# A four-layer graph network: the first gathers issued in the first stage, and layer 2's outer additions divided three to five instead of four to four

**Trace summary.** How to read it: one execution, slowest core, us unless ns; L and a number is a source line. 1 busy time by engine, 2 the same in 40 slices (tenths; PEclk the granted TensorE clock), 3 DMA queues, 4 the chain that set the end, 5 groups by cost and what they waited for, 6 DMA issues and landing times. The chain is left out here.

```text
span 4631.5 us, 90136 instructions
## 1 busy us (share of the span) xinstructions
PE 4354.0 (94%) x21114; PEld 3401.7 (73%) x21114; DVE 3952.0 (85%) x11900; ACT 2626.7 (57%) x6042; POOL 3208.7 (69%) x3920
## 2 busy tenths in 40 slices
PE   6999998659999999999996999999969999999998
PEld 3666665338888888888875888888746666788887
DVE  4677778989999999999984999999957777888887
ACT  1787777544555555555553777777731111255554
POOL 4555553867777777777745888888656666588887
PEclk8999998769999999999996999999989999999999
DMA  5977777983444444444445999999945555788885
GB/s 154 242 221 222 221 222 231 341 272 108 155 147 153 148 154 148 153 149 152 150 140 157 295 295 293 296 293 296 276 143 176 175 175 175 237 261 263 260 262 171
DMA packets 911650, 970.49 MB, mean 210 GB/s; under 512 B 104938, under 2 KB 867672, under 8 KB 911306
## 3 DMA queue, kind: packets, MB, share of 16 engines
q1 hardware_dynamic: 501268, 472.10, 34.0%
q10 hardware_dynamic: 327254, 315.21, 20.1%
q0 software_dynamic: 82784, 179.41, 13.3%
HBM read 654.95 MB, written 363.57 MB: 220 GB/s over the span
## 5 line engine op out<-in xcount | busy, mean ns | idle before, releaser
L607 POOL DMA_INDIRECT layer_xg<-in_x,edge_rows x392 | 386.1, 985 | 333.0 <-PE layer_t_ps L657 240.8
L955 POOL DMA_INDIRECT nodes_near_rows<-x_d,nodes_cur x392 | 417.5, 1065 | 237.0 <-POOL nodes_cur L950 168.9
L1697 POOL DMA_INDIRECT layer_xg<-x_d,edge_rows x392 | 377.0, 962 | 212.3 <-PE layer_x_ps L1772 136.4
L1263 POOL DMA_INDIRECT nodes_near_rows<-hh_d,source_row x392 | 394.9, 1007 | 124.3 <-issue 89.3
L1078 PE MATMUL nodes_h_ps<-w_h,nodes_x2T 128*128 128x272 f32 x1568 | 392.2, 393 | 8.1 <-ACT nodes_x2T L1155 8.1
L1847 ACT ACTIVATE layer_xT<-layer_x_ps 128x512 f32<-128x512 f32 x196 | 116.9, 597 | 496.6 <-PE layer_x_ps L1772 450.4
L1088 PE MATMUL nodes_hid_ps<-nodes_zT,w_a 128*128 128x256 f32 x1568 | 372.3, 380 | 0.7 <-issue 0.7
L672 PE MATMUL layer_kv_ps<-w_kv,layer_xT 128*128 128x512 f32 x784 | 371.8, 597 | 0.9 <-DVE layer_made L821 0.9
L1068 PE MATMUL nodes_out_ps<-w_b,nodes_hid 128*128 128x256 f32 x1568 | 371.1, 380 | 0.6 <-ACT nodes_hid L1147 0.5
L1787 PE MATMUL layer_kv_ps<-w_kv,layer_xT 128*128 128x512 f32 x784 | 370.7, 595 | 0.0
L970 POOL TENSOR_TENSOR nodes_x2b<-nodes_x,row_L_gnn_ln_b 128x512 f32<-128x512 f32 x196 | 263.9, 1347 | 148.1 <-DMA x_d<-nodes_x2b 141.6
(11 more groups left out here) (247 smaller groups left out, 12779.5 us busy)
## 6 DMA issues: line engine op xcount, KB each, us to landing
layer_msg<-msg_d SPq DMA_DIRECT2D x784, 132.0 KB, 3.3
nodes_xin<-x_d SPq DMA_DIRECT2D x392, 256.0 KB
hh_d<-nodes_hh ACTq DMA_DIRECT2D x196, 264.0 KB
x_d<-layer_y ACTq DMA_DIRECT2D x196, 256.0 KB
x_d<-nodes_x2b ACTq DMA_DIRECT2D x196, 256.0 KB
nodes_hin<-hh_d SPq DMA_DIRECT2D x196, 256.0 KB
x_d<-nodes_x ACTq DMA_DIRECT2D x196, 256.0 KB
layer_xin<-x_d SPq DMA_DIRECT2D x196, 256.0 KB
```

Source lines behind the costliest of these rows:

```text
L607: gp.indirect_dma_start(out=xg[:, c % 8, k, :], out_offset=None, in_=x, in_offset=bass.IndirectOffsetOnAxis(ap=edge_rows[:, c, k:k + 1], a ...
L955: gp.indirect_dma_start(out=near_rows[:, r, h, :], out_offset=None, in_=x1_d, in_offset=bass.IndirectOffsetOnAxis(ap=cur[:, r, h:h + 1], a ...
L1263: gp.indirect_dma_start(out=near_rows[:, u % NR, h, :], out_offset=None, in_=hh_d, in_offset=bass.IndirectOffsetOnAxis(ap=source_row[:, 2 ...
L1697: gp.indirect_dma_start(out=xg[:, c % 8, k, :], out_offset=None, in_=x3_d, in_offset=bass.IndirectOffsetOnAxis(ap=edge_rows[:, c, k:k + 1] ...
```

**Old kernel.**

| | before |
|---|---|
| time, median of 3 (lowest to highest) | 4630.44 us (4629.35 to 4638.15) |
| profiled execution: time, span | 4633.16 us, 4631.5 us |
| mean granted TensorE clock | 0.965 |
| busy: PE, DVE, ACT, POOL | 4354.0, 3952.0, 2626.7, 3208.7 us |
| within layer 2, 2700 to 2800 us: PE, DVE, ACT, POOL | 97.02, 95.63, 77.86, 86.78 us |
| there: DMA share, GB/s | 0.96, 295 |

**Computes.**

```python
def _L2_gnn_ref(x, edge_index, W, att_src, att_dst, bias, ln_w, ln_b):   # edges and self loops
    h = (x @ W).reshape(n, H, C)
    e = leaky_relu(a_src[src] + a_dst[dst])            # a_src, a_dst: products of h, 8 heads
    alpha = softmax of e over the edges of one dst
    out = segment_sum(h[src] * alpha[..., None], dst).reshape(n, H * C) + bias
    y = out + x
    return layernorm(y) * ln_w + ln_b

edge_index = stack([src, dst])                         # 50,000 nodes, 25,000 edges sorted by dst
x = layernorm(x + L0(x, Wq, Wk, Wv, src, dst))         # attention over edges, k[src] * q[dst]
x = layernorm(x + L1(x, edge_index, W1, b1, W2, b2))   # sum of neighbours, MLP
x = layernorm(x + L2(x, edge_index, W, att_src, att_dst, bias, ln_w, ln_b))
x = layernorm(x + L3(x, edge_index, edge_attr, Wq, bq, Wk, bk, Wv, bv, We, Ws, bs))
return x                                               # 50,000 x 256 f32
```

**Patch.** Three things. The gathers of the first two chunks of layer 0 are issued at the end of `prepare`, into a buffer that outlives it, and `prepare` no longer clears its semaphores at its end. In layer 2 the outer sum of every eighth unit (u % 8 = 7) moves from GpSimd to VectorE, and ScalarE waits for gathered rows once a group instead of at every unit. In layer 3 two bias loads are issued after the first gather has landed, and the third when the second half of the stage begins.

```diff
@@ buffers kept until layer 0 has ended
+    xg0 = for_layer0.enter_context(nc.sbuf_tensor("xg0", [P, 8, 2, D], F32))
+    used = []
+    src_in0, dst_in0 = ([nc.alloc_semaphore(f"{name}{k}") for k in range(8)] for name in ("src_in0_", "dst_in0_"))
+    used.extend(src_in0 + dst_in0)
+    AHEAD = 2
+
+    def gather_ends(gp, c):
+        for k, arrived in enumerate((src_in0, dst_in0)):
+            gp.indirect_dma_start(out=xg0[:, c % 8, k, :], out_offset=None, in_=a["x"],
+                                  in_offset=bass.IndirectOffsetOnAxis(ap=edge_rows[:, c, k:k + 1], axis=0))\
+              .then_inc(arrived[c % 8], 16)
@@ stage(body, tag, clear=False)
             body(sb, ps, sem, sems, nc.Block)
-            nc.clear_and_free_semaphores(used)
-            nc.all_engine_barrier()
+            if clear:
+                nc.clear_and_free_semaphores(used)
+                used.clear()
+                nc.all_engine_barrier()
@@ prepare, GpSimd, at its end
                 gp.sem_inc(iotas, 1)
+                gp.wait_ge(rows_ready, 2)
+                for c in range(AHEAD):
+                    gather_ends(gp, c)
@@ prepare, VectorE
-                nc.vector.tensor_copy(edge_rows[:, :, 0], ends_ps[0][:, 0:EC])
-                nc.vector.tensor_scalar(edge_rows[:, :, 1], dst_i[:, :], float(N - 1), None, ALU.min)
+                nc.vector.tensor_copy(edge_rows[:, :, 0], ends_ps[0][:, 0:EC]).then_inc(rows_ready, 1)
+                nc.vector.tensor_scalar(edge_rows[:, :, 1], dst_i[:, :], float(N - 1), None, ALU.min).then_inc(rows_ready, 1)
@@ layer0, GpSimd
-                for c in range(EC):
+                for c in range(AHEAD, EC):
...
-                    for k, arrived in enumerate((src_in, dst_in)):
-                        gp.indirect_dma_start(out=xg[:, c % 8, k, :], out_offset=None, in_=x,
-                                              in_offset=bass.IndirectOffsetOnAxis(ap=edge_rows[:, c, k:k + 1], axis=0))\
-                          .then_inc(arrived[c % 8], 16)
+                    gather_ends(gp, c)
@@ nodes2
+        def by_gpsimd(u):
+            return u % GU in (1, 3, 5)
+
+        def outer_ready(eng, u):
+            mine = sum(by_gpsimd(v) == by_gpsimd(u) for v in range(u + 1))
+            eng.wait_ge(outer_filled[int(by_gpsimd(u))], mine)
@@ nodes2, GpSimd
-                    if u is not None and u % 2:
+                    if u is not None and by_gpsimd(u):
@@ nodes2, SyncE, before the load of xin
-                            sp.wait_ge(outer_filled[u % 2], (u - XR) // 2 + 1)
+                            outer_ready(sp, u - XR)
@@ nodes2, TensorE, before the sums of a unit
-                        if u >= 4 and u % 2:
+                        if u >= 4 and by_gpsimd(u - 4):
                             pe.wait_ge(scaled_done, u - 3)
                         elif u >= 4:
-                            pe.wait_ge(outer_filled[0], (u - 4) // 2 + 1)
+                            outer_ready(pe, u - 4)
@@ nodes2, VectorE
-                        ve.wait_ge(outer_filled[u % 2], u // 2 + 1)
+                        outer_ready(ve, u)
...
-                        if u % 2 and u >= 4:
+                        if by_gpsimd(u) and u >= 4:
                             ve.wait_ge(outer_normed, u - 3)
-                        scaled = outer_rows[:, u % 4, :, :] if u % 2 else in_halves(agg[u % 4])
+                        scaled = outer_rows[:, u % 4, :, :] if by_gpsimd(u) else in_halves(agg[u % 4])
...
-                    if u is not None and u % 2 == 0:
+                    if u is not None and not by_gpsimd(u):
@@ nodes2, ScalarE, step of lag 3
-                        act.wait_ge(near_in[u % NR], u // NR * 32 + 32)
                         if u % GU == GU - 1 or u == UNITS - 1:
                             g, u0 = u // GU, u // GU * GU
+                            for v in range(u0, u + 1):
+                                act.wait_ge(near_in[v % NR], v // NR * 32 + 32)
@@ layer3, SyncE
-                sp.dma_start(root_bias[:, :], row(a["L3_gnn_bs"], D)).then_inc(root_bias_in, 16)
+                sp.dma_start(q_bias[:, :], row(a["L3_gnn_bq"], D)).then_inc(bias_in, 16)
+                sp.wait_ge(dst_in[0], 16)
                 for k, name in enumerate(("L3_gnn_bk", "L3_gnn_bv")):
                     sp.dma_start(kv_bias[:, k * D:(k + 1) * D], row(a[name], D)).then_inc(bias_in, 16)
-                sp.dma_start(q_bias[:, :], row(a["L3_gnn_bq"], D)).then_inc(bias_in, 16)
-                sp.wait_ge(dst_in[0], 16)
...
+                        if u == 0:
+                            sp.dma_start(root_bias[:, :], row(a["L3_gnn_bs"], D)).then_inc(root_bias_in, 16)
@@ the stages: layer0, nodes1, nodes2 and layer3 get clear=True, prepare doesn't
```

More of the change, by code:

```diff
@@ L192, in _build, with stage @@
     w0_q = for_layer0.enter_context(nc.sbuf_tensor("w0_q", [P, KC, D], F32))
-    def stage(body, tag):
-        used = []
+    xg0 = for_layer0.enter_context(nc.sbuf_tensor("xg0", [P, 8, 2, D], F32))
[8 more added lines that the diff above has]
+              .then_inc(arrived[c % 8], 16)
+    def stage(body, tag, clear=False):
         with ExitStack() as ctx:
@@ L276, in prepare @@
         cast, turned, counts_ready, folded = sem("cast"), sem("turned"), sem("counts_ready"), sem("folded")
-        first_cast, first_out, d, pl = sem("first_cast"), sem("first_out"), sem("d"), sem("pl")
+        first_cast, first_out, d, pl, rows_ready = sem("first_cast"), sem("first_out"), sem("d"), sem("pl"), sem("rows_ready")
         with block() as blk:
@@ L541, in layer0 @@
         src_f = sb("src_f", [P, TILES])
-        xg = sb("xg", [P, 8, 2, D])
         xT = sb("xT", [P, 2, 2, KC, P])
@@ L557, in layer0 @@
         agg = [ps(f"agg{k}", 2) for k in range(2)]
-        src_in, dst_in = sems("src_in", 8), sems("dst_in", 8)
         turned, copied, q_done, kv_done, q_copied = sem("turned"), sem("copied"), sem("q_done"), sem("kv_done"), sem("q_copied")
@@ L650, in body @@
                             r = c % 8
-                            pe.wait_ge(src_in[r], c // 8 * 16 + 16)
-                            pe.wait_ge(dst_in[r], c // 8 * 16 + 16)
+                            pe.wait_ge(src_in0[r], c // 8 * 16 + 16)
+                            pe.wait_ge(dst_in0[r], c // 8 * 16 + 16)
                             if c >= 1:
@@ L657, in body @@
                                     last = nc.tensor.transpose(t_ps[:, (k * KC + i) * P:(k * KC + i + 1) * P],
-                                                               xg[:, r, k, i * P:(i + 1) * P], ident[:, :])
+                                                               xg0[:, r, k, i * P:(i + 1) * P], ident[:, :])
                             last.then_inc(turned, 1)
@@ L2018, in layers_1_and_2 @@
             att_own = ctx.enter_context(nc.sbuf_tensor("att_own", [P, TILES, 2 * H], F32))
-            stage(lambda *tools: nodes1(*tools, att_own), "nodes1")
-            stage(lambda *tools: nodes2(*tools, att_own), "nodes2")
+            stage(lambda *tools: nodes1(*tools, att_own), "nodes1", clear=True)
+            stage(lambda *tools: nodes2(*tools, att_own), "nodes2", clear=True)
     stage(prepare, "prepare")
-    stage(layer0, "layer0")
+    stage(layer0, "layer0", clear=True)
     for_layer0.close()
     layers_1_and_2()
-    stage(layer3, "layer3")
+    stage(layer3, "layer3", clear=True)
 _INS = ["x", "src", "dst", "edge_attr_256", "L0_gnn_Wq", "L0_gnn_Wk", "L0_gnn_Wv", "L1_gnn_W1", "L1_gnn_b1", "L1_gnn_W2",
```

**Predicted.** The prediction took a loop of VectorE and TensorE to bound layer 2, with GpSimd beside it. From 4630 us it added 14 for VectorE's addition and took off 4 for the start: 4640 us, range 4612 to 4652.

**Outcome.** About level: a run takes 0.19% more time than it did.

Over 24 runs each, the changed kernel took 4641.66 us (4635.52 to 4647.79) and the one before 4633.29 us (4626.32 to 4638.15). The ratio is 1.0019, 95% interval 1.0013 to 1.0025: 8.8 us slower (6 to 12 us), against the median of 24 runs, which is 2.9 us above the 4630.44 us of the first three. In a single profiled execution the span grew from 4631.5 to 4641.3 us.

A forecast was written before the change was run, and what follows sets the result against it.

The forecast's parts named there:

- the 14 us that were forecast: Layer 2: VectorE's added outer addition lengthens the kernel by 24 x about 0.6 us = 14 us.
- GpSimd stands beside the loop: Layer 2: GpSimd, though nearly full, waits for VectorE and holds nobody; the change takes 1.27 us a group from it.
- the addition lands inside the loop: Layer 2: VectorE gains 0.66 us a group in its step with the maxima, on the VectorE-TensorE cycle; about 0.6 us counts.
- The start: Kernel start: issuing the first gather in the first stage moves layer 0's first transposes up some 4 us, part perhaps lost.
- The strongest way to the other side: Layer 2: GpSimd's additions secretly hold back the sums; a group falls some 0.7 us, giving 4609 us; faster by over 0.2%: 0.25.
- ScalarE's wait once a group and layer 3's loads: Layer 2's relaxed wait for gathered rows frees nothing that waits; layer 3's moved bias loads should do nothing.

The follow-up runs named there:

- the other four: The changed kernel with outer additions four and four, GpSimd taking u % 8 = 1, 2, 3, 5: 4637.81 us, ratio 1.0014 to the kernel before.

**Why the prediction was right.**

The prediction was 4640 us and the measurement 4641.66 us, with the mechanism as forecast. The forecast change was 10 us on a base of 4630 us, the measured one 8.8 us on one of 4633.29 us, so a part of the agreement to 2 us is luck. The prediction held it likeliest that the kernel gets slower by over 0.2% (chance 0.42), and gave 0.33 to a change within 0.2%. The measured 0.19%, with an interval of 0.13 to 0.25%, doesn't decide between these two.

**The main cause.** In layer 2 the outer addition of every eighth unit moved from GpSimd (1.27 us) to VectorE (0.66 us recorded, 0.58 us of its time), and VectorE's step with the maxima of a group grew from 4.97 to 5.55 us. The other steps of the group kept their lengths within 0.02 us: it went from 35.92 to 36.51 us, and 24 groups of 0.6 us are the 14 us that were forecast (the prediction writes units where it means groups). In the profiles 13.1 us were lost between the first and the last `own` product, with a first group that was 0.7 us shorter by itself (39.69 and 39.01 us). With the additions divided four and four again, and all the rest of the change kept, a group took 35.91 us and the kernel 4624.41 us, 7.5 us less than the kernel before instead of 8.8 us more.

**That GpSimd stands beside the loop** of VectorE and TensorE was the step on which the sign hung, since GpSimd waited only 0.8 us in 35.9 and looked like the limit. It held: with the eighth unit's addition made by no engine a group still took 35.91 us, and GpSimd's wait before `own` grew from 13.0 to 25.2 us in 600 us. The prediction read it from the waits, in which no engine waited for GpSimd. That was too little for the conclusion, since these views show none even in the kernel with five additions on GpSimd, in which GpSimd sets the pace. What tells the two apart is the length of VectorE's `nodes_shift`, the instruction before it reads an outer sum: at most 0.152 us before the change, 0.9 us once a group with five additions on GpSimd.

**That the addition lands inside the loop** held as well. The loop was read as seven steps of VectorE without a pause, the eighth step of TensorE behind them, and VectorE waiting for that. The words without a pause are not exact: once a group VectorE waits 0.61 us for TensorE's sums in the fourth step and 0.24 us in the fifth, so TensorE holds it there too. The moved addition stands behind both pauses, at the end of the fifth step, and no other follows before the wait that closes the loop. With four and four additions, but VectorE's one moved from the step ahead of its wait for TensorE into the step with the maxima, the group took 36.51 us with the same work on each engine, and the wait grew from 0.78 to 1.36 us. The kernel took 4637.81 us, against 4624.41 us with the usual units.

**The start** had the right sign and was put at 4 us. All that the change does outside the split of the additions measured 7.5 us, between 3 and 12 us. The profile shows 3.8 us of it at the first transposition, counted from the row numbers, and 2.4 us at the second, as ScalarE's load of its tables (1.28 us) now stands in the way; some loss of this kind had been allowed for. At layer 2's first gather the five profiled kernels with the new start are 2.0 to 4.1 us ahead of the one before. Which part belongs to the gathers, and which to the clearing of semaphores that was dropped, wasn't separated, and the interval doesn't demand a rest.

**The strongest way to the other side**, 4609 us through a hidden hold of GpSimd, is excluded by the run without the addition: its group stayed at 35.91 us, where that way needed one about 0.7 us shorter. It also lay outside the prediction's own range of 4612 to 4652 us. What is true in it: GpSimd's own limit is close. With five additions on GpSimd and three on VectorE the group took 36.44 us and GpSimd hardly waited (3.2 us in 600). By estimate, four and four lies between a limit of VectorE and TensorE at 35.92 us and one of GpSimd at about 35.1 us (35.9 less its wait of 0.8).

**ScalarE's wait once a group and layer 3's loads** were put at nothing. A group with the new wait and four and four additions took what it took before (35.91 us), and the stretch from the last `own` product to the end of the kernel is 1256.3 us before and 1256.1 us after. That stretch differs between the profiles of the five kernels with the same layer 3, from 1253.6 to 1256.4 us, so an effect of the moved loads under 3 us can't be seen in it.

**What to carry to other kernels.**

When several engines are busy for 95% and more, count who waits for whom before shifting work: relief of an engine that waits for others, and that no one waits for, only lengthens its waits. Don't take a view of waits without its name for proof: look also for an instruction that is longer than its likes just before the result of that engine is read, or leave the work out of a kernel and measure. Within a loop that goes from one engine to another and back, an operation costs its duration in the part that the loop runs through (0.58 us of a recorded 0.66), and one taken out of the part that ends in a wait gains nothing, so choose the step in which an operation stands before choosing its engine. And a split is a question with two sides: here one operation of eight too many on either engine costs 0.5 to 0.6 us a group.

**What the runs showed of the hardware beyond that.**

The Trainium skill, "Perfetto Trace Analysis", section "Optimizing Scalar/DVE Operations", warns that offloading between GpSimd and VectorE might not help, as they share a read port to SBUF. No sign of such contention is seen here: with 67, 50 and 83 outer additions on GpSimd in 600 us, one of them took 1274, 1272 and 1275 ns, and VectorE's took 658, 659 and 655 ns. VectorE's addition reads one operand from PSUM and one from SBUF, and neither engine's addition was timed with the other engine idle, so that says nothing of other operations. The shift failed for another reason, the order of the work.

The first group of layer 2 has two lengths in the profiles: 39.0 to 40.1 us in four of the six profiles (39.69 before the change, 39.01 after) and 33.71 us in two (four and four, and the other four). The later groups of one profile agree within 0.03 us in all kernels with four or fewer additions on GpSimd. The 6 us are as much as many of these kernels differ by, so the spans of single profiles mustn't be compared without a look at this group. Each kernel was profiled once, so it isn't shown that one kernel has both lengths; the split of the additions alone doesn't decide it, as four and four has 39.69 us before the change and 33.71 us after it. What decides between the two wasn't tried.

With the first gathers in flight, the end of the first stage came later: from the store of `first_edges` to the first load of layer 0 it took 4.34 us (26.95 to 31.29), so the gathered rows now wait for the stage's end. Before, the store was issued at 24.50 us and that load at 26.69 us, 2.19 us. In the other four profiles with the early gathers it took 3.02 to 4.44 us. Whether the gathers slow that store wasn't tested.
